# Cross attention: scores over 96 or 104 full rows of zero-padded key tiles instead of four groups of 24 rows

## The chip, the cores and the metric

The kernel runs on one core of a Trainium2 chip. The metric is the device time of one execution in microseconds (us); lower is better. A core has TensorE (PE; its weight loads are listed as PEld), VectorE (DVE), ScalarE (ACT), GpSimd (POOL) and SyncE (SP), which here only issues DMAs. The engines run their own instruction streams and wait for each other on semaphores.

## The reference, cut to what matters

The program is a two-layer decoder block on x of shape (4, 256, 256). Each layer adds three residual branches: attention, cross attention, feed-forward. The change touches one branch, the cross attention of the second layer:

```python
q = apply_axial_rope((x @ Wq).reshape(b, n, 32, 8), pos)        # 32 heads of 8 dimensions
k = apply_axial_rope((ctx @ Wk).reshape(b, 256, 32, 8), pos)
w = softmax(einsum('bqhd,bkhd->bhqk', q, k) / sqrt(8))          # 4 batches, 256 x 256 scores a head
x = x + einsum('bhqk,bkhd->bqhd', w, v).reshape(b, n, 256) @ Wout + bout
```

## The kernel before, in words

`program` runs the six branches one after the other. `cross_attention` (from L1994) is the fifth. Its work:

**Preparation.** SP loads weights. PE computes angles (L2097: matmuls with only 2 contracted rows), V (L2101), the transposes of the layer norm (L234), then the projections of Q and K (L2114, L2117). DVE and ACT make the sine and cosine tables (L2289 to L2295, L2243); DVE multiplies (L2309, L2310), POOL adds the two halves of the rotation (L2379), ACT and DVE split each value into a high and a low part of the one-pass float type F32R (L2252, L2302). The products q·k are kept exact enough by contracting three terms for each dimension: high·high, high·low, low·high. So a head of 8 dimensions contracts 24 rows (`ROWS`).

**Slabs.** Four heads form a slab (`HEADS` = 4, `SLABS` = 8). SP writes the split values to the DRAM scratch `scr_s` (L2079) and reads them back (L2085) so that head j of each slab lies at partitions 32j to 32j+24 of the tiles `qs` and `ks`, which hold all eight slabs. This goes in three batches: slab 0, slabs 1 to 3, slabs 4 to 7. One batch is 6 writes and 8 reads; the reads wait until the writes of their batch have landed.

**The loop.** A step is one slab and one batch element: `STEPS` = 32, numbered n = 4·slab + b. For each step:

- `scores` (L2134): 8 matmuls of 24 rows x 128 weights against 256 columns, in two halves u of two heads each. DVE takes the row maxima from PSUM (`maxima`, L2323), and splits them in two parts (L2334, L2336).
- `turn_maxima` (L2146): two transposes bring the maxima to rows; ACT copies them to `max_row` (L2267).
- `turned_scores` (L2159, L2162): for each head and half of the keys the transposed scores, a 24-row matmul, and then a 2-row matmul of ones against the maxima, which subtracts the maximum in PSUM. ACT takes the exponentials (L2259).
- `mix` (L2175): the exponentials against V and a column of ones, 9 columns a head, the four heads side by side in four column groups. Two steps share one PSUM bank; after every second step ACT copies it (L2270), PE transposes it (`turn_outputs`, L2185) and DVE divides (L2345, L2350).

The order on PE is written out by hand and is a software pipeline over n: scores(n, 0); heads 0 and 1 of turned_scores(n-2); turn_maxima(n-1); scores(n, 1); head 2; on odd n from 5 turn_outputs; head 3; mix(n-3). ACT and DVE have matching orders. PE starts a batch's first step when its reads have landed.

Then att is transposed (L2216), multiplied by Wout (L2222) and added to x (L2367).

Of the kernel before, what the change touches and what calls it, by code (L numbers as in the profile page):

```python
# [12 lines left out]
F32 = mybir.dt.float32  # L13
I32 = mybir.dt.int32
ALU = mybir.AluOpType
# [3 lines left out]
P = 128  # L19
B, T, DIM = 4, 256, 256  # L20
TOK = B * T
# [1972 lines left out]
def cross_attention(nc, K):  # L1994
# [5 lines left out]
    STEPS = SLABS * B  # L2000
    ROWS = 3 * XHD
    with ExitStack() as ctx:
        t = Tools(nc, ctx, "y_")
# [13 lines left out]
        r1, r2 = ([t.sb(f"rot{i}_{j}", [P, 512]) for j in range(2)] for i in range(2))  # L2017
        qs, ks = (t.sb(n, [P, SLABS, TOK], F32R) for n in ("qs", "ks"))
        v9 = t.sb("v9", [P, NT, XH, XHD + 1])
        nmax = [t.sb(f"nmax{i}", [P, HEADS, NC]) for i in range(2)]  # L2020
        split = [t.sb(f"split{i}", [P, NC, P], F32R) for i in range(2)]
        max_row = [t.sb(f"max_row{i}", [P, T], F32R) for i in range(2)]
        ones_r = t.sb("ones_r", [P, P], F32R)
        eT = [[a[:, half * NC * T:(half + 1) * NC * T] for a in two for half in range(2)] for two in (angle, whole)]
# [11 lines left out]
        slab_out = t.sem("slab_out")  # L2036
        slab_in = [t.sem(f"slab_in{n}") for n in range(3)]
        s_full = [t.sem(f"s_full{u}") for u in range(2)]
        maxed = [t.sem(f"maxed{u}") for u in range(2)]
# [4 lines left out]
                               "out_t", "out_sb", "y_done", "added", "high", "low"))  # L2044
        prep, o_zero, hi_done, split_ready, m_full, row_ready, mix_done, o_copied, o_turned, shared, scaled = (
            t.sem(s) for s in ("prep", "o_zero", "hi_done", "split_ready", "m_full", "row_ready", "mix_done",
                               "o_copied", "o_turned", "shared", "scaled"))
# [5 lines left out]
        hs = lambda half: slice(half * 512, (half + 1) * 512)  # L2053
        group = lambda a, j, n: a[32 * j:32 * j + n]
        BATCHES = ((0, 1), (1, 4), (4, 8))
# [5 lines left out]
        def _(sp):  # L2061
# [8 lines left out]
            sp.dma_start(bout[:, :], broadcast(K["bout1"], 0, P)).then_inc(loaded[3], 16)  # L2070
            sp.dma_start(wout[:, :, :], K["Wout1"].rearrange("(k p) n -> p k n", p=P)).then_inc(loaded[3], 16)
            for n, (first, last) in enumerate(BATCHES):
                k, rows = first // HEADS, slice(32 * (first % HEADS), 32 * (last - 1) % P + 32)
                if first % HEADS == 0:
                    sp.wait_ge(high, 4 * (k + 1))
                    sp.wait_ge(low, 4 * (k + 1))
                for kind, order in enumerate(PARTS):
                    for x, part in enumerate(order):
                        sp.dma_start(staged[kind, 32 * first:32 * last, x, :],  # L2079
                                     (qhl, khl)[kind][part][rows, k, :].bitcast(F32)).then_inc(slab_out, 16)  # L2080
                sp.wait_ge(slab_out, 96 * (n + 1))
                for kind, slabs in enumerate((qs, ks)):
                    for j in range(HEADS):
                        source = staged[kind].rearrange("(s j r) x t -> j (r x) s t", j=HEADS, r=XHD)
                        sp.dma_start(group(slabs, j, ROWS)[:, first:last, :].bitcast(F32), source[j, :, first:last, :]  # L2085
                                     ).then_inc(slab_in[n], 16)
            for k, n in enumerate((32, 32, 64, 32)):
                sp.wait_ge(loaded[k], n)
            for n in range(len(BATCHES)):
                sp.wait_ge(slab_in[n], 128)  # L2090

        @block.tensor
        def _(pe):
# [27 lines left out]
            pe.wait_ge(prep, 2)  # L2121
            pe.wait_ge(o_zero, 2)

            def scores(n, u):

                s, b = divmod(n, B)
                for i, (first, last) in enumerate(BATCHES):
                    if (s, b, u) == (first, 0, 0):
                        pe.wait_ge(slab_in[i], 128)
                if n:  # L2130
                    pe.wait_ge(maxed[u], n)
                for c in range(NC):
                    for j in (2 * u, 2 * u + 1):
                        last = pe.matmul(sbanks[j][:, c * T:(c + 1) * T],  # L2134
                                         group(qs, j, ROWS)[:, s, b * T + c * P:b * T + (c + 1) * P],
                                         group(ks, j, ROWS)[:, s, b * T:(b + 1) * T], start=True, stop=True,
                                         skip_group_check=True)
                last.then_inc(s_full[u], 1)
# [10 lines left out]
            def turned_scores(n, j):  # L2149

                s, b = divmod(n, B)
                bank = turned[j % 2]
                used = 2 * n + j // 2
                if used:
                    pe.wait_ge(expd[j % 2], used)
                if j == 0:
                    pe.wait_ge(row_ready, n + 1)
                for ck in range(NC):
                    pe.matmul(bank[:, ck * T:(ck + 1) * T], group(ks, j, ROWS)[:, s, b * T + ck * P:b * T + (ck + 1) * P],  # L2159
                              group(qs, j, ROWS)[:, s, b * T:(b + 1) * T], start=True, stop=False,  # L2160
                              skip_group_check=True)
                    last = pe.matmul(bank[:, ck * T:(ck + 1) * T], group(ones_r, j, 2)[:, :],  # L2162
                                     group(max_row[n % 2], j, 2)[:, :], start=False, stop=True, skip_group_check=True)
                last.then_inc(t_full[j % 2], 1)
# [63 lines left out]
        def _(act):  # L2228
# [32 lines left out]
            for n in range(STEPS + 5):  # L2261
# [3 lines left out]
                if 0 <= n - 1 < STEPS:  # L2265
                    act.wait_ge(m_full, n)
                    act.activation(max_row[(n - 1) % 2][:, :], misc[:, 0:T], ACT.Copy).then_inc(row_ready, 1)  # L2267
                if finished(n):
# [12 lines left out]
        def _(dve):  # L2281
# [34 lines left out]
            dve.memset(mixed[:, :], 0.0).then_inc(o_zero, 1)  # L2316
            dve.tensor_copy(ones_r[:, :], K["ones"][:, :]).then_inc(o_zero, 1)
            dve.wait_ge(prep, 2)
# [8 lines left out]
            def split_maxima(n):  # L2327

                to = split[n % 2][:, :, :].rearrange("p c (j r) -> p j c r", r=32)
                for u in range(2):  # L2330
# [40 lines left out]
        def _(pool):  # L2371
            pool.memset(v9[:, :, :, XHD], 1.0).then_inc(prep, 1)
            for i in range(2):
                last = pool.memset(split[i][:, :, :].bitcast(F32), 0.0)
            last.then_inc(prep, 1)
            ln.gpsimd(pool)
            for n, (kind, k, half) in enumerate(ROT):
                pool.wait_ge(rot_read, n + 1)
                pool.tensor_tensor((qT, kT)[kind][:, k, hs(half)], r1[n % 2][:, :], r2[n % 2][:, :], ALU.add  # L2379
                                   ).then_inc(roted, 1)  # L2380
            pool.wait_ge(loaded[3], 32)
            for c in range(2):
# [319 lines left out]
```

## Time and profile before

| | |
|---|---|
| device time, median of 3 runs | 2440.23 us (2440.04 to 2440.66) |
| device time of the profiled execution | 2439.5 us |
| span of the profiled execution, first to last instruction | 2437.7 us |
| PE busy | 2159.3 us, 89% of the span |
| DVE, ACT, POOL busy | 1516.2, 1211.6, 650.5 us |
| mean granted TensorE clock | 0.90 of full speed |

Times in the trace count from the start of the span. Cross attention runs from about 2063 to 2356 us, its loop from 2110.45 us. A line of a timeline gives start, duration, engine, source line, operation, tiles and shapes ("24*128" is 24 rows x 128 weight columns); xN merges N neighbours of one kind, and a bracket gives the engine's idle time before it and what ended it. "PEclk" is the granted TensorE clock: 1.00 is 2.4 GHz and 0.50 is 1.2 GHz, the two levels that occur.

### The profile page before, as it was taken

Reading aid. Unit: us, or ns where it says so; the run is one execution under the profiler, and the core shown is the slowest. Engines: PE = TensorE matmul, PEld = TensorE weight load, DVE = VectorE, ACT = ScalarE, POOL = GpSimd, SP = SyncE. Lnnn points to the kernel's source line nnn. Section 1 sums busy time; section 2 is a strip of 40 time slices with the busy share of each in tenths; the row PEclk is TensorE's granted clock in tenths of the full one; section 3 lists DMA queues with packets and bytes.
Section 4 is the critical chain, followed back from the end, with each engine's and each line's share of the span. In section 5 each row is a group of like instructions: output and inputs, shape, how many; then the busy total and the mean of one; then the engine's idle time right before and its main releaser. Section 6 shows DMA issues by size and latency. Waiting matters only on the chain. (4 is left out here: it accounts for less than half of the span.)

```text
span 2437.7 us, 37330 instructions
## 1 busy us (share of the span) xinstructions
PE 2159.3 (89%) x13108; PEld 1734.5 (71%) x13108; DVE 1516.2 (62%) x2701; ACT 1211.6 (50%) x2713; POOL 650.5 (27%) x396
## 2 busy tenths in 40 slices
PE   4799999999999999999999886699969998699977
PEld 2588778778777877877877885488856665366646
DVE  6756865866785686686678523655456665644443
ACT  4365556565566565656556543233325554344332
POOL 0333442442343244243234401000023332200010
PEclk8799999999999999999999897799989999755569
DMA  3111101201210110120120000211000101430010
GB/s 107 47 25 57 44 23 58 61 8 55 61 44 24 57 44 24 57 61 9 55 61 18 5 10 11 61 50 49 15 24 26 26 26 37 124 84 1 1 39 18
DMA packets 148383, 98.16 MB, mean 40 GB/s; under 512 B 85924, under 2 KB 123814, under 8 KB 148200
## 3 DMA queue, kind: packets, MB, share of 16 engines
q1 hardware_dynamic: 148200, 95.81, 14.1%
q8 instruction: 104, 1.70, 0.3%
q14 instruction: 79, 0.65, 0.1%
HBM read 84.10 MB, written 11.67 MB: 39 GB/s over the span
## 5 line engine op out<-in xcount | busy, mean ns | idle before, releaser
L753 ACT ACTIVATE d_padded<-d_f 64x256 f32<-64x256 f32 x512 | 194.3, 379 | 231.7 <-PE d_f L585 220.9
L786 ACT ACTIVATE d_KX<-d_y 128x512 f32<-128x512 f32 x256 | 152.9, 597 | 150.5 <-PE d_y L647 150.5
L1120 POOL TENSOR_TENSOR d_fb<-d_fb,k_minus_half 128x8 f32<-128x8 f32 x32 | 53.7, 1679 | 523.9 <-DVE d_fb L979 523.9
L2323 DVE TENSOR_REDUCE y_nmax<-y_s 128x4 f32<-128x1024 f32 x64 | 78.3, 1225 | 109.7 <-PE y_s L2134 109.7
L609 PE MATMUL d_f<-a_w_z,k_xnT 128*128 128x256 f32 x512 | 120.6, 390 | 17.4 <-ACT d_z L766 12.8
L609 PEld LDWEIGHTS d_f<-a_w_z,k_xnT 128*128 128x128 f32 x512 | 96.4, 193 | 47.8 <-ACT d_z L766 18.4
L1138 POOL TENSOR_TENSOR d_at<-d_E,d_KX 128x512 f32<-128x512 f32 x64 | 121.7, 1932 | 4.9 <-DVE d_KX L1006 4.9
L1036 DVE TENSOR_TENSOR d_prod<-d_inv,d_prob 128x1 f32<-128x1 f32 (+14 forms) x240 | 112.4, 468 | 12.5 <-DMA d_prob<-scr_d 4.8
L631 PE MATMUL d_w<-d_w_out,d_ogT 128*128 128x256 f32 x512 | 116.7, 387 | 0.6
L585 PE MATMUL d_f<-a_w_v,d_quarters 128*128 128x512 f32 x256 | 116.9, 600 | 0.0
L1057 DVE TENSOR_TENSOR d_nLT<-d_w,d_z 128x512 f32<-128x512 f32 x32 | 22.1, 692 | 148.0 <-PE d_w L640 147.6
L631 PEld LDWEIGHTS d_w<-d_w_out,d_ogT 128*128 128x128 f32 x512 | 98.1, 194 | 15.7 <-issue 2.5
L1079 DVE TENSOR_TENSOR d_nLT<-d_w,d_nL 128x512 f32<-128x512 f32 x32 | 22.0, 688 | 129.5 <-PE d_w L640 129.5
L1104 POOL TENSOR_TENSOR d_M<-d_kT 128x512 f32<-128x512 f32 x32 | 48.3, 1530 | 189.0 <-ACT d_kT L761 189.0
L1127 POOL TENSOR_TENSOR d_L2T<-d_nLT,d_fo 128x512 f32<-128x512 f32 x64 | 92.7, 1469 | 5.8 <-DVE d_fo L984 5.8
L1143 POOL TENSOR_TENSOR d_C<-d_M,k_off_blocks 128x512 f32<-128x512 f32 x64 | 93.1, 1481 | 2.5 <-DVE d_M L1017 2.5
L879 DVE SCALAR_TENSOR_TENSOR d_vT<-d_padded,d_tap,d_vT 128x1024 f32<-128x1024 f32 x64 | 92.1, 1440 | 2.3
L585 PEld LDWEIGHTS d_f<-a_w_v,d_quarters 128*128 128x128 f32 x256 | 45.7, 189 | 61.7 <-issue 37.3
L1104 POOL TENSOR_TENSOR d_M<-d_qT 128x512 f32<-128x512 f32 x32 | 50.2, 1589 | 146.9 <-ACT d_qT L761 146.9
L805 ACT ACTIVATE d_junk<-d_nLT 128x128 f32<-128x128 f32 x256 | 79.0, 309 | 13.7 <-DVE d_nLT L1082 5.2
L640 PE MATMUL d_w<-d_TdT,d_C 128*128 128x128 f32 x512 | 71.0, 283 | 16.5 <-DMA d_TdT<-scr_t 16.5
L640 PE MATMUL d_w<-d_KX,d_at 128*128 128x128 f32 x512 | 64.7, 280 | 23.5 <-issue 23.5
(432 smaller groups left out, 6013.9 us busy)
## 6 DMA issues: line engine op xcount, KB each, us to landing
d_g_row<-g_rows SPq DMA_DIRECT2D x32, 512.0 KB, 4.6
a_w_k<-W_qkvz SPq DMA_DIRECT2D x16, 512.0 KB, 5.1
a_w_q<-W_qkvz SPq DMA_DIRECT2D x16, 512.0 KB, 6.0
a_w_v<-W_qkvz SPq DMA_DIRECT2D x16, 512.0 KB, 7.0
a_w_z<-W_qkvz SPq DMA_DIRECT2D x16, 256.0 KB, 3.3
d_w_out<-W_out SPq DMA_DIRECT2D x16, 256.0 KB, 2.9
f_w<-W1T SPq DMA_DIRECT2D x22, 128.0 KB, 2.2
f_w<-W3T SPq DMA_DIRECT2D x22, 128.0 KB, 2.3
```

The costliest lines, as they stand in the source:

```text
L585: last = pe.matmul(bank[:, :], own, w_in[min(j, 2)][:, k, :], start=(k == 0), stop=(k == KC - 1))
L609: last = pe.matmul(front.bank(s, f)[:, i * 256:(i + 1) * 256], xnT[:, k, columns(2 * j + i)], w_in[3][:, k, :], start=(k == 0), stop=(k == ...
L631: last = pe.matmul(work.bank(s, base + YO + j)[:, i * 256:(i + 1) * 256], unit(ogT[2 * c + a], b), w_out[:, a, :], start=(a == 0), stop=(a ...
L640: last = pe.matmul(unit(work.bank(s, u), b), lhsT(b), rhs(b), start=True, stop=True)
L753: last = act.activation(padded[j % NCB][64 * half:64 * (half + 1), 2 * (f % 2) + i, TAPS - 1:], front.bank(s, f)[64 * i:64 * (i + 1), half ...
L786: act.activation(out[:, :], ybank[a][:, :], ACT.Copy).then_inc(y_read[a], 1)
L879: link(dve.scalar_tensor_tensor(out=y, in0=src[:, :, k:k + T], scalar=w[:, j, k:k + 1], in1=y, op0=ALU.mult, op1=ALU.add))
L1036: ch.link(dve.tensor_tensor(prod[:, 0:i, 0:i], inv[:, 0:i, 0:i], broadcast(prob[:, i, 0:i], 1, i), ALU.mult))
L1104: pool.tensor_tensor(sq[j][half][:, :], v, v, ALU.mult).then_inc(sq_done, 1)
L1127: pool.tensor_tensor(tile4(ufac[g]), tile4(usil[g]), col4(fo[:, g % 2, :], g // 2), ALU.mult).then_inc(uf_ready, 1)
L1138: pool.tensor_tensor(at[g][:, :], E[g][:, :], KQm[c][:, :], ALU.mult).then_inc(at_ready, 1)
L1143: pool.tensor_tensor(tile4(C[g]), tile4(M[g]), over(K["off_blocks"]), ALU.mult).then_inc(c_ready, 1)
```

## The change

- `ks`, `max_row` and `ones_r` go. Keys lie in `km[i][j]`: for each of two slabs in turn (i) and each head (j) a whole tile of 128 partitions, in which only rows 24j to 24j+24 hold keys. The other rows are zero, except two rows from 96 on (96+2j and 97+2j), which are one.
- `qs` holds the four heads of a slab at partitions 0 to 96 without gaps, and rows 96 to 104 are for the maxima of the four heads, two rows each. ACT writes them there (L2267 before), and `split_maxima` puts them at columns 96 to 104.
- `scores` contracts 96 rows (`MAX`): all four heads' queries against the tile of one head. `turned_scores` contracts 104 rows (`ALL`), which adds the maxima in the same matmul: the 2-row matmul goes.
- POOL fills the eight `km` tiles in `clear_keys` (a per-partition mask times ones, 128 x 1024 each): four of them ahead of its rotations, four behind them and ahead of the additions of `bout`.
- SP reads `qs` with one DMA a batch, and the keys slab by slab in `load_keys`, four DMAs of 96 KB each. Slabs 0 and 1 go with the first two batches. Slabs 2 to 7 follow the third batch, each after the last turned_scores of the slab two before.

```diff
+    MAX = HEADS * ROWS
+    ALL = MAX + 2 * HEADS
...
-        qs, ks = (t.sb(n, [P, SLABS, TOK], F32R) for n in ("qs", "ks"))
+        qs = t.sb("qs", [P, SLABS, TOK], F32R)
+        km = [[t.sb(f"km{i}_{j}", [P, TOK], F32R) for j in range(HEADS)] for i in range(2)]
+        max_rows = t.sb("max_rows", [P, HEADS])
...
-        max_row = [t.sb(f"max_row{i}", [P, T], F32R) for i in range(2)]
-        ones_r = t.sb("ones_r", [P, P], F32R)
...
+            def load_keys(s):
+
+                sp.wait_ge(km_clear[s % 2], HEADS)
+                for j in range(HEADS):
+                    sp.dma_start(km[s % 2][j][j * ROWS:(j + 1) * ROWS, :].bitcast(F32),
+                                 staged[1].rearrange("(h r) x t -> h (r x) t", r=XHD)[HEADS * s + j]
+                                 ).then_inc(km_in[s % 2], 16)
...
-                for kind, slabs in enumerate((qs, ks)):
-                    for j in range(HEADS):
-                        source = staged[kind].rearrange("(s j r) x t -> j (r x) s t", j=HEADS, r=XHD)
-                        sp.dma_start(group(slabs, j, ROWS)[:, first:last, :].bitcast(F32), source[j, :, first:last, :]
-                                     ).then_inc(slab_in[n], 16)
+                sp.dma_start(qs[0:MAX, first:last, :].bitcast(F32),
+                             staged[0].rearrange("(s f) x t -> (f x) s t", s=SLABS)[:, first:last, :]
+                             ).then_inc(slab_in[n], 16)
+                if n < 2:
+                    load_keys(n)
+            for s in range(2, SLABS):
+                for k in range(2):
+                    sp.wait_ge(t_full[k], 2 * B * (s - 1))
+                load_keys(s)
...
-            pe.wait_ge(o_zero, 2)
+            pe.wait_ge(o_zero, 1)
...
+                if b == 0 and u == 0:
+                    pe.wait_ge(km_in[s % 2], 16 * HEADS * (s // 2 + 1))
...
-                for c in range(NC):
-                    for j in (2 * u, 2 * u + 1):
+                for j in (2 * u, 2 * u + 1):
+                    for c in range(NC):
                         last = pe.matmul(sbanks[j][:, c * T:(c + 1) * T],
-                                         group(qs, j, ROWS)[:, s, b * T + c * P:b * T + (c + 1) * P],
-                                         group(ks, j, ROWS)[:, s, b * T:(b + 1) * T], start=True, stop=True,
+                                         qs[0:MAX, s, b * T + c * P:b * T + (c + 1) * P],
+                                         km[s % 2][j][0:MAX, b * T:(b + 1) * T], start=True, stop=True,
                                          skip_group_check=True)
...
-                    pe.matmul(bank[:, ck * T:(ck + 1) * T], group(ks, j, ROWS)[:, s, b * T + ck * P:b * T + (ck + 1) * P],
-                              group(qs, j, ROWS)[:, s, b * T:(b + 1) * T], start=True, stop=False,
-                              skip_group_check=True)
-                    last = pe.matmul(bank[:, ck * T:(ck + 1) * T], group(ones_r, j, 2)[:, :],
-                                     group(max_row[n % 2], j, 2)[:, :], start=False, stop=True, skip_group_check=True)
+                    last = pe.matmul(bank[:, ck * T:(ck + 1) * T],
+                                     km[s % 2][j][0:ALL, b * T + ck * P:b * T + (ck + 1) * P],
+                                     qs[0:ALL, s, b * T:(b + 1) * T], start=True, stop=True, skip_group_check=True)
...
-                    act.activation(max_row[(n - 1) % 2][:, :], misc[:, 0:T], ACT.Copy).then_inc(row_ready, 1)
+                    s, b = divmod(n - 1, B)
+                    act.activation(qs[MAX:ALL, s, b * T:(b + 1) * T], misc[MAX:ALL, 0:T], ACT.Copy
+                                   ).then_inc(row_ready, 1)
...
-            dve.tensor_copy(ones_r[:, :], K["ones"][:, :]).then_inc(o_zero, 1)
...
-                to = split[n % 2][:, :, :].rearrange("p c (j r) -> p j c r", r=32)
+                to = split[n % 2][:, :, MAX:ALL].rearrange("p c (j x) -> p j c x", x=2)
...
+            ident = K["ident"][:, MAX:ALL].rearrange("p (j x) -> p j x", x=2)
+            pool.tensor_tensor(max_rows[:, :], ident[:, :, 0], ident[:, :, 1], ALU.add).then_inc(rows_made, 1)
+            pool.wait_ge(rows_made, 1)
+            def clear_keys(i):
+
+                for j in range(HEADS):
+                    pool.tensor_scalar(km[i][j][:, :].rearrange("p (n t) -> p n t", t=P),
+                                       broadcast(K["ones"][:, :], 1, TOK // P), max_rows[:, j:j + 1], None, ALU.mult
+                                       ).then_inc(km_clear[i], 1)
+
             ln.gpsimd(pool)
+            clear_keys(0)
             for n, (kind, k, half) in enumerate(ROT):
...
+            clear_keys(1)
             pool.wait_ge(loaded[3], 32)
```

## Rows read from the trace of the kernel before

**Rows 1.** The page: busy tenths of PE and granted clock, 40 equal slices.

```profile
PE   4799999999999999999999886699969998699977
...
PEclk8799999999999999999999897799989999755569
```

**Rows 2.** Windows of all engines: busy us, instructions; granted clock, DMA share, GB/s.

```profile
1600.00:1650.00 50.00, 50.00 (x283) 42.13 (x283) 28.31 (x45) 18.42 (x30) 0.00 (x0) 1.00 0.16 46
1900.00:1950.00 50.00, 46.40 (x263) 34.16 (x262) 32.48 (x34) 27.34 (x80) 20.63 (x10) 1.00 0.09 24
2065.00:2072.00 7.00, 7.00 (x8) 2.48 (x8) 5.17 (x23) 1.97 (x3) 1.64 (x1) 0.50 0.83 264
2072.00:2074.60 2.60, 2.60 (x7) 2.04 (x7) 2.53 (x3) 0.60 (x1) 0.00 (x0) 0.50 0.00 0
2074.80:2083.00 8.20, 7.60 (x35) 4.99 (x33) 5.53 (x7) 5.47 (x11) 0.00 (x0) 0.99 0.01 2
2160.28:2174.18 13.90, 13.90 (x93) 9.02 (x90) 6.21 (x11) 5.49 (x11) 0.00 (x0) 0.50 0.02 5
2132.48:2327.08 194.60, 194.60 (x1233) 126.22 (x1233) 87.00 (x154) 76.90 (x154) 0.00 (x0) 0.50 0.11 28
2327.08:2343.43 16.35, 14.12 (x95) 8.07 (x91) 1.23 (x6) 5.82 (x11) 0.00 (x0) 0.57 0.00 1
```

**Rows 3.** Timeline of PE, one step of the loop without turn_outputs.

```profile
2229.78 0.79 PE L2134 MATMUL y_s<-y_ks,y_qs 24*128 24x256 f32 x4
2230.37 0.58 PE L2159 MATMUL y_t<-y_qs,y_ks 24*128 24x256 f32 x2
2230.59 0.58 PE L2162 MATMUL y_t<-y_max_row,y_ones_r 2*128 2x256 f32 x2
...
2231.53 0.69 PE L2146 MATMUL y_m<-k_ident,y_split 128*128 128x128 f32 x2
2232.14 0.79 PE L2134 MATMUL y_s<-y_ks,y_qs 24*128 24x256 f32 x4
2232.74 0.58 PE L2159 MATMUL y_t<-y_qs,y_ks 24*128 24x256 f32 x2
...
2233.89 1.90 PE L2175 MATMUL y_o<-y_whole,y_v 128*9 128x256 f32 x16
2235.72 0.58 PE L2134 MATMUL y_s<-y_ks,y_qs 24*128 24x256 f32 x2
```

**Rows 4.** Timeline of PE, full-row F32R matmuls in the experts; transposes in the preparation.

```profile
1758.43 0.28 PE L1183 MATMUL f_out<-f_swh,f_g_h 128*128 128x256 f32 x1
...
1759.74 0.28 PE L1185 MATMUL f_out<-f_swh,f_g_l 128*128 128x256 f32 x1
...
2077.09 2.19 PE L234 MATMUL y_s<-k_ident,y_xn 128*128 128x128 f32 x16
```

**Rows 5.** Timeline of ACT in a step with turn_outputs.

```profile
2223.50 1.08 ACT L2259 ACTIVATE y_whole<-y_t 128x512 f32<-128x512 f32 x2 [2.49 <-PE y_t L2162]
...
2224.73 0.62 ACT L2270 ACTIVATE y_oT<-y_o 128x512 f32<-128x512 f32 x1
```

**Rows 6.** Timeline of POOL, DVE and PE ahead of the loop.

```profile
2084.59 2.50 POOL L2379 TENSOR_TENSOR y_kT<-y_rot 128x512 f32<-128x512 f32 x2 [16.05 <-DVE y_rot L2310]
...
2105.02 5.08 POOL L2383 TENSOR_TENSOR k_xs<-k_xs,y_bout 128x1024 f32<-128x1024 f32 x2
...
2105.76 2.15 DVE L2302 SCALAR_TENSOR_TENSOR y_qhl<-y_qT,y_qhl 128x512 fp32r<-128x512 f32 x1 [1.82 <-ACT y_qhl L2252]
...
2108.41 1.78 DVE L2317 CAST y_ones_r<-k_ones 128x128 fp32r<-128x128 f32 x1
...
2110.45 0.81 PE L2134 MATMUL y_s<-y_ks,y_qs 24*128 24x256 f32 x8 [8.43 <-DVE y_ones_r L2317]
```

**Rows 7.** Timeline of SP's DMA issues; group of scores by line, idle before it.

```profile
2115.59 1.55 SPq L2085 DMA_DIRECT2D y_qs<-scr_s  x4
...
2139.77 1.56 SPq L2085 DMA_DIRECT2D y_qs<-scr_s  x4
...
L2134 PE MATMUL y_s<-y_ks,y_qs 24*128 24x256 f32 x224 | 44.4, 493 | 6.1 <-DMA y_ks<-scr_s 6.1
```

More of the change, by code:

```diff
@@ L2037, in cross_attention @@
         slab_in = [t.sem(f"slab_in{n}") for n in range(3)]
+        km_clear = [t.sem(f"km_clear{i}") for i in range(2)]
+        km_in = [t.sem(f"km_in{i}") for i in range(2)]
         s_full = [t.sem(f"s_full{u}") for u in range(2)]
@@ L2044, in cross_attention @@
                                "out_t", "out_sb", "y_done", "added", "high", "low"))
-        prep, o_zero, hi_done, split_ready, m_full, row_ready, mix_done, o_copied, o_turned, shared, scaled = (
-            t.sem(s) for s in ("prep", "o_zero", "hi_done", "split_ready", "m_full", "row_ready", "mix_done",
+        prep, rows_made, o_zero, hi_done, split_ready, m_full, row_ready, mix_done, o_copied, o_turned, shared, scaled = (
+            t.sem(s) for s in ("prep", "rows_made", "o_zero", "hi_done", "split_ready", "m_full", "row_ready", "mix_done",
                                "o_copied", "o_turned", "shared", "scaled"))
@@ L2053, in cross_attention @@
         hs = lambda half: slice(half * 512, (half + 1) * 512)
-        group = lambda a, j, n: a[32 * j:32 * j + n]
         BATCHES = ((0, 1), (1, 4), (4, 8))
@@ L2089, in _ @@
             for n in range(len(BATCHES)):
-                sp.wait_ge(slab_in[n], 128)
+                sp.wait_ge(slab_in[n], 16)
+            for i in range(2):
+                sp.wait_ge(km_in[i], 16 * HEADS * SLABS // 2)
         @block.tensor
@@ L2128, in scores @@
                     if (s, b, u) == (first, 0, 0):
-                        pe.wait_ge(slab_in[i], 128)
+                        pe.wait_ge(slab_in[i], 16)
+                if b == 0 and u == 0:
+                    pe.wait_ge(km_in[s % 2], 16 * HEADS * (s // 2 + 1))
                 if n:
                     pe.wait_ge(maxed[u], n)
-                for c in range(NC):
-                    for j in (2 * u, 2 * u + 1):
+                for j in (2 * u, 2 * u + 1):
+                    for c in range(NC):
                         last = pe.matmul(sbanks[j][:, c * T:(c + 1) * T],
-                                         group(qs, j, ROWS)[:, s, b * T + c * P:b * T + (c + 1) * P],
-                                         group(ks, j, ROWS)[:, s, b * T:(b + 1) * T], start=True, stop=True,
+                                         qs[0:MAX, s, b * T + c * P:b * T + (c + 1) * P],
+                                         km[s % 2][j][0:MAX, b * T:(b + 1) * T], start=True, stop=True,
                                          skip_group_check=True)
```

## The prediction, on record before the changed kernel ran

> **What bounds the kernel now.** I read the page's 40 slices first. PE is busy nearly everywhere, so what PE waits for matters little; but the clock row falls to 5 in slices 36 to 38, where the loop of cross attention runs, although PE shows 9 there [rows 1]. Next the windows. From step 4 to step 31 of the loop PE is busy 194.60 of 194.60 us, and all of it at a granted clock of 0.50, 1.2 GHz. Two steps take 13.90 us (5.94 and 7.96), in which DVE is busy 6.21 and ACT 5.49 [rows 2]. So PE bounds this stage, at half its clock, and DVE and ACT have more than half of their time free. The third view is PE's timeline of one step: the pieces follow each other without a wait: scores 0.59 us (2229.78 to 2230.37), two heads of turned_scores 1.16, two transposes 0.61, scores 0.60, two heads 1.15, mix 1.83; 5.94 in all [rows 3].
>
> Why is the clock low? Idle time isn't the reason, as PE has none. What differs is how many rows the matmuls use. The experts (128 rows) run at 1.00 with PE busy throughout, the latent attention (128 rows) at 1.00 with PE busy 46.4 of 50 us. In the preparation of this stage eight matmuls of 2 rows fill 7.00 of 7.00 us at 0.50; then full-row matmuls start at 2072, and from 2074.8 the clock is 0.99 [rows 2]. Before it rose, PE had been just as busy, but with 2 rows. In the loop the one-pass matmuls have 24 or 2 rows [rows 3].
>
> **The change: TensorE.** In each step 8 matmuls of 24 rows become 8 of 96, and 8 of 24 with 8 of 2 become 8 of 104. Only mix keeps its form (128 rows already). I take it that the clock then goes to 1.00 for most of the loop, as it did behind 2072.
>
> Durations at 1.00: a full-row F32R matmul of 256 columns, each with its own weight load, takes (1759.74 − 1758.43) / 11 = 0.12 us from start to start and ends 0.28 after its start; a transpose of 128 columns 2.19 / 16 = 0.14 [rows 4]. mix holds PE 1.83 us at 0.50 [rows 3], so some 0.95 at 1.00, plus 0.15 for the last one-pass matmul to leave the array ahead of it (my estimate, half the 0.3 or so at 0.50).
>
> A step without turn_outputs: 16 x 0.12 + 2 x 0.14 + 1.1 = 3.3 us, and nothing has to wait long: the first exponential of a step starts some 0.9 us in (five matmuls of scores and head 0 at 0.12, then the last one's 0.28), the second ends at 2.0 (the pair takes 1.08 [rows 5]), head 3 goes at 2.05 and mix ends at 3.4.
>
> A step with turn_outputs gets a wait that PE's slow clock hid. The outputs are copied by ACT behind two exponentials and the maxima: from the first exponential to the copy's end 2223.50 to 2225.35 is 1.85 us [rows 5]. So the copy ends at 0.9 + 1.85 = 2.8 us of the step, while PE would be there at 2.0. Then four transposes 0.55, head 3 0.24 and 0.15, mix about 1.0: 4.8 us.
>
> Two steps: 3.4 + 4.8 = 8.2 us, over DVE's 6.2 and ACT's 5.5, so no engine becomes the bound; the chain over ACT does. In the 0.8 us of that wait the array has nothing, so I expect the clock to fall now and then, for a few us each. At 0.50 two steps take: 16 x 0.21 (the pitch of 2230.37 to 2230.59 [rows 3]) + 0.5 + 1.9 = 5.8, and with 1.85 us of ACT behind a first exponential at 1.5, then 0.85 + 0.43 + 0.1 + 1.83, 6.6 to 6.8: 12.6 us. That is below 13.90 too, because the 2-row matmuls go. Bounds for the likeliest case: 8.2 (never low) and 9.6 (low for a third of the work); I take 8.8, nearer to the first since most of each pair is dense. Steps 4 to 31 are 14 pairs: 14 x (13.90 − 8.8) = 71 us gained (60 to 80).
>
> The drain from 2327.08 takes 16.35 us at 0.57 [rows 2]. It has waits on ACT in it; I take 11 us, a gain of 5 (2 to 7).
>
> **The preparation.** `ones_r` goes. PE's first scores waited for it until 2110.45; that cast took 1.78 us, as POOL's additions held it up [rows 6]: 2 us gained at most, if the first reads have landed by then.
>
> The four fills ahead of POOL's rotations lie in a gap of 16.05 us [rows 6], so for POOL alone they are free. No row shows this operation: POOL took 1.25 us for 512 columns (2.50 for two) and 2.54 for 1024 with two inputs (5.08 for two) [rows 6], so the four take 5 to 10 us. But DVE makes the angles in that gap (5.53 us busy in 8.20 [rows 2]), and DVE's SBUF operations and POOL's hold each other up here: L2302 took 2.15 us where POOL's addition had begun before it [rows 6]. Bounds: 0 if the fills and DVE don't meet, 8 us if DVE stands for all of them. I take 4 later. Net with `ones_r`: the loop starts 2 us later (−2 to +6).
>
> The four fills behind the rotations delay only the additions of `bout`, which nothing needs before the end, and the keys of slab 1, whose DMAs come behind writes that take until 2115.59 [rows 7]: nothing, unless the fills take over 2.5 us each.
>
> **The DMAs.** Slab 1: before, its batch's reads were issued at 2115.59 and PE stood still for 6.1 us until 2132.48 [rows 2, 7], 16.9 us for 2.3 MB (8 reads of 3 slabs of 96 KB). Now 1.15 + 0.39 MB are ahead of slab 1: two thirds, 11 us, and the issue comes some 3 us later (prologue +4, three issues fewer −1). So step 4 starts at about 2129.5, 3 us earlier than before.
>
> Slab 2 is new on the path. Its keys can't be issued before the third batch's `qs`, and that waits for the third batch's writes (2139.77 before [rows 7], about the same now). `qs` is 1.57 MB; the second batch's own rate, 2.3 MB in 16.9 us beside the writes of the third, gives the slow bound, 11 us, and twice that rate the quick one, 6 us; the keys another 1.5 to 3. They land at 2147 to 2154; step 8 would be due at 2129.5 + 2 x 8.8 = 2147. A wait of 0 to 7 us; I take 3.5. Slabs 3 to 7 have two steps (over 8 us) from the release of their tiles to their first use, against four issues (1.6 us) and some 3 us of transfer: hidden. If the cover is gone, the price is that of slab 2, six times less one.
>
> **The sum** against the profiled execution, 2439.5 us (its span 2437.7 and 1.8 around it; 0.03% under the median): slab 1 −3 (the later loop start is inside it), pairs −71, slab 2 +3.5, drain −5: −75.5, so 2364 us. The likeliest case's own range is 2345 to 2390.
>
> **A rule that speaks against it.** The Trainium skill, "TensorE: Matmul & The Clock Gate", Part 1, says that sustained PE activity releases the clock and idle gaps bring it down. By that rule the loop before, with PE busy 194.60 of 194.60 us, should have had 2.4 GHz; the trace disagrees with 0.50. By the rule the change would leave the clock where it is, and the sum would be the first rival's. Part 3 of that page holds that small contractions should be packed at 32-row places to run at the same time, and that a weight load overlaps a running matmul only where the row groups differ. By that, full-row tiles lose twice. The experts disagree on the second point: 12 full-row matmuls, each with its own load, start 0.12 us apart [rows 4].
>
> **Rivals.**
> 1. The clock stays at 0.50, since something else in the loop keeps it low (mix's 9 columns or the transposes, which remain). For: both are half of a step. Against: the transposes at 2077.09 are in the stretch of 0.99. Time: 14 x (13.90 − 12.6) = 18 us gained, with slab 1 −3: 2439.5 − 21 = 2419 us; slab 2's wait vanishes as step 8 comes later. Chance 0.11.
> 2. The clock swings between its levels at each pair, because of the wait in the step with turn_outputs. For: that wait is real. Against: at 0.50 the wait is nearly gone and PE dense again. Half and half: a pair of (8.2 + 12.6) / 2 = 10.4 us, 49 gained in the pairs, 53 in all with slab 1, the drain and slab 2: 2386; up to 2405 if the low level has the upper hand. Chance 0.11.
> 3. Slower: the clock stays at 0.50, and the weight loads are no longer hidden. Now the loads go to row groups that don't run; with full rows every load meets a running matmul. At 0.50 the margin is 1.3 us a pair, so it decides from 1.3 / 32 = 0.04 us of unhidden load a matmul. If each stood for half of its pitch, 0.1 us, a pair took 12.6 + 3.2 = 15.8: 14 x 1.9 = 27 us more, 2463 us with slab 1. Against: the experts' 0.12 us [rows 4]. Chance 0.04.
> 4. The slab reads become the bound: each of slabs 2 to 7 waits 5 us: 6 x 5 − 3.5 = 26 more than my sum: 2390, still inside the second rival's times; I count it there.
>
> **The numbers.** Likeliest 0.74, 2364 us. A measurement can tell 0.2%, 4.9 us. Faster 0.94 (likeliest and rivals 1, 2), same 0.02, slower 0.04. The range 2343 to 2402 takes in the likeliest and most of the second rival; it leaves out the first, the third and a little at either end, together some 0.18.
>
> **What would show it right or wrong.** The granted clock between steps 4 and 31: near 1.00 with short falls, or 0.50. The pitch of a step with and without turn_outputs: 4.8 and 3.4 us. The matmuls of L2134's successor starting 0.12 us apart (0.21 would be the low clock, more would be unhidden loads). PE's idle time at slab 2 put down to the keys' DMA, 0 to 7 us, and none at slabs 3 to 7. DVE's angle chain stretched by POOL's fills. The prediction falls if the clock doesn't move, or if PE waits at every slab.

## The result and the profile after

The changed kernel takes 2358.84 us (median of 4 runs, 2355.50 to 2362.02) against 2440.14 us (2438.54 to 2440.66) before: ratio 0.9668, 95% interval 0.9651 to 0.9684. The forecast was 2364 us, faster. The profiled execution took 2362.02 us, 2360.3 of it span.

The page first, PE's busy tenths and its granted clock in 40 slices:

```profile
PE   5699999999999999899999987579996999878867
...
PEclk9789999999999999999999999789997999979988
```

Before, the clock row fell to 5 in slices 36 to 38, inside the loop, with PE at 9 [rows 1]. A slice is 59.0 us now, and the two that lie inside the loop, 37 and 38 (2124 to 2242 us), show 9 and 9, though PE is less busy there (8 and 8). The windows give the numbers behind it: steps 0 to 3 up to the rise of the clock, steps 4 to 31, a pair of steps of the steady loop, the stretch behind the wait for slab 2, and the drain, in which no new scores start (columns as in [rows 2]):

```profile
2115.28:2131.40 16.12, 12.06 (x52) 11.18 (x53) 12.47 (x14) 5.67 (x10) 12.81 (x5) 0.50 0.84 241
2132.75:2255.76 123.01, 106.54 (x1013) 79.80 (x1009) 85.88 (x156) 79.73 (x154) 0.00 (x0) 0.99 0.17 50
2173.65:2182.22 8.57, 7.51 (x76) 5.59 (x72) 6.12 (x12) 5.69 (x12) 0.00 (x0) 1.00 0.18 50
...
2151.90:2155.30 3.40, 3.40 (x17) 3.40 (x17) 1.59 (x2) 1.46 (x3) 0.00 (x0) 0.50 0.00 0
...
2255.76:2265.90 10.14, 7.44 (x79) 4.33 (x75) 1.23 (x6) 5.81 (x11) 0.00 (x0) 1.00 0.01 2
```

Steps 4 to 31 took 194.60 us at 0.50 [rows 2]; they take 123.01 at 0.99. A pair of steps is 8.57 us instead of 13.90. DVE's and ACT's work in a pair is what it was (6.12 and 5.69), so nothing was taken from them. PE's timeline of one such pair:

```profile
2182.22 0.74 PE L2153 MATMUL y_s<-y_km,y_qs 96*128 96x256 f32 x4
2182.80 0.65 PE L2178 MATMUL y_t<-y_qs,y_km 104*128 104x256 f32 x4
2183.28 0.38 PE L2165 MATMUL y_m<-k_ident,y_split 128*128 128x128 f32 x2
2183.42 0.72 PE L2153 MATMUL y_s<-y_km,y_qs 96*128 96x256 f32 x4
2183.97 0.42 PE L2178 MATMUL y_t<-y_qs,y_km 104*128 104x256 f32 x2
2185.45 0.63 PE L2202 MATMUL y_m<-k_ident,y_oT 128*128 128x128 f32 x4 [1.05 <-ACT y_oT L2289]
2185.83 0.48 PE L2178 MATMUL y_t<-y_qs,y_km 104*128 104x256 f32 x2
2186.24 1.05 PE L2192 MATMUL y_o<-y_angle,y_v 128*9 128x256 f32 x16
2187.22 0.74 PE L2153 MATMUL y_s<-y_km,y_qs 96*128 96x256 f32 x4
...
2189.81 1.05 PE L2192 MATMUL y_o<-y_whole,y_v 128*9 128x256 f32 x16
2190.79 0.39 PE L2153 MATMUL y_s<-y_km,y_qs 96*128 96x256 f32 x1
```

The step with `turn_outputs` takes 5.00 us (2182.22 to 2187.22), the other 3.57. Four matmuls of 104 rows take 0.48 us, 0.12 each. The one wait of the pair is 1.05 us, for ACT's copy of the mixed outputs. PE's waits over the whole loop, by the line that waited (total, times, longest):

```profile
PE y_m L2202 <- ACT y_oT L2289: 14.7, 14, 1.1
PE y_s L2153 <- DMA y_km<-scr_s: 7.9, 2, 6.1
PE y_m L2165 <- DVE y_split L2354: 3.5, 2, 3.1
```

The second line is 6.1 us ahead of the first scores and 1.7 at slab 2; slab 1 and slabs 3 to 7 have none. To add it all up I take the stage from its first DMA to the first DMA of the next stage, in the queue of SP: 2063.28 and 2356.76 before, and after

```profile
2065.01 0.31 SPq L2065 DMA_DIRECT2D y_posT<-posT  x1
...
2278.24 0.40 SPq L2461 DMA_DIRECT2D m_gu_i<-wq_gateT  x1
```

The stage took 293.48 us and takes 213.23:

| part | before | after | change |
|---|---|---|---|
| first DMA to first scores | 47.17 | 50.27 | +3.1 |
| steps 0 to 3 | 22.03 | 17.47 | −4.6 |
| steps 4 to 31 | 194.60 | 123.01 | −71.6 |
| drain, as in [rows 2] | 16.35 | 10.14 | −6.2 |
| to the next stage's first DMA | 13.33 | 12.34 | −1.0 |

That is −80.2 in the stage. The rest of the program took 2.8 us more in this execution, so the span fell by 77.4.

### The profile page after: what moved, and what is told of

Read it like the earlier page. It is cut to its first block and busy times, and to the rows that moved or that the text cites. A ratio compares the mean times of both kernels' runs of the same rounds, so it can differ in the third digit from the quotient of the medians.

```text
span 2360.3 us, 36850 instructions
## 1 busy us (share of the span) xinstructions
PE 2068.6 (88%) x12852; PEld 1689.3 (72%) x12852; DVE 1521.5 (64%) x2700; ACT 1214.2 (51%) x2713; POOL 672.6 (28%) x405
## 5 line engine op out<-in xcount | busy, mean ns | idle before, releaser
L1973 POOL TENSOR_TENSOR l_e<-l_e,l_inv 128x512 f32<-128x512 f32 (+1 forms) x32 | 47.0, 1468 | 144.1 <-DVE l_inv L1937 137.5
```

## The experiments

The theory: the loop ran at 1.2 GHz because its matmuls used few rows of the array, and what the change brings is the clock. Rivals: the gain comes from having fewer matmuls, or the clock is set by something else in the loop. The kernel before, run beside the experiments, had medians of 2436.9 to 2439.0 us. Each ratio is to those runs.

**1. Only the number of rows: `e1_rows24`.** The changed kernel with the contraction cut to 24 rows; same instructions, same order. It leaves the other heads' keys and the maxima out of the sums.

```diff
-  qs[0:MAX, s, ...], km[s % 2][j][0:MAX, ...]     # scores
+  qs[0:ROWS, s, ...], km[s % 2][j][0:ROWS, ...]
-  km[s % 2][j][0:ALL, ...], qs[0:ALL, s, ...]     # turned scores
+  km[s % 2][j][0:ROWS, ...], qs[0:ROWS, s, ...]
```

> The changed kernel with the same tiles, DMAs, fills, number and order of matmuls, but scores and turned_scores contract only rows 0 to 24 of the tiles (so the keys of heads 1 to 3 and the maxima are left out of the contraction). Theory: the granted clock of the loop follows how many rows of the array the matmuls use. Then the loop is back at 0.50, two steps take about 12.6 us in place of the 8.57 that the changed kernel shows, and the time is 14 x 4.0 + some 4 of the drain over 2359 us: about 2419 us (2405 to 2428). Rival: the clock rose because the stream on TensorE has fewer and larger instructions of one tile shape. Then the clock stays near 1.00 and the time at 2359 us (2354 to 2364).

2435.4 us, ratio 0.9987 (0.9971 to 1.0004): the whole gain is gone. A pair of steps in the windows, and the start of a step on PE:

```profile
2164.48:2178.72 14.24, 14.24 (x74) 9.36 (x74) 6.11 (x11) 5.80 (x11) 0.00 (x0) 0.50 0.09 29
```

```profile
2164.01 1.22 PE L2153 MATMUL y_s<-y_km,y_qs 24*128 24x256 f32 x4
2165.03 1.05 PE L2178 MATMUL y_t<-y_qs,y_km 24*128 24x256 f32 x4
2166.01 0.69 PE L2165 MATMUL y_m<-k_ident,y_split 128*128 128x128 f32 x2
```

And the kernel after in its first steps, before its clock rose:

```profile
2130.04 1.20 PE L2153 MATMUL y_s<-y_km,y_qs 96*128 96x256 f32 x4
2131.04 0.81 PE L2178 MATMUL y_t<-y_qs,y_km 104*128 104x256 f32 x4
```

The clock is back at 0.50. At that clock four matmuls follow each other as fast with 24 rows (1.02 us, 2164.01 to 2165.03) as with 96 (1.00, 2130.04 to 2131.04), and only with 96 did the clock rise. So the number of rows decides here, and the theory holds as far as this pair of runs goes. The price was a miss: a pair is 14.24 us, not 12.6. Where four matmuls take 1.02 us, before, four took 0.59 [rows 3]. At the same clock and with as many rows, the kernel before was quicker, and the two differ in where the heads lie: there at rows 32 apart, here all at row 0. That agrees with what the Trainium skill, "TensorE: Matmul & The Clock Gate", Part 3, says of small contractions packed at 32-row places, which run together. The full-row tiles give that overlap up. Without the clock, eight matmuls a step fewer don't quite pay for it in the loop: 14.24 us a pair against 13.90.

**2. Full rows for the maxima alone: `e2_wide_maxima`.** The kernel before, with its 2-row matmul widened to 128 rows by masks; `oT` has one buffer instead of two, for space.

```diff
-  ones_r = t.sb("ones_r", [P, P], F32R)
+  ones_r = [t.sb(f"ones_r{j}", [P, P], F32R) for j in range(HEADS)]
-  group(ones_r, j, 2)[:, :], group(max_row[n % 2], j, 2)[:, :]
+  ones_r[j][:, :], max_row[n % 2][:, :]
```

> The kernel before, with one thing changed: the 2-row matmul against the maxima contracts 128 rows (four tiles of ones in two rows each, the whole of max_row). Work on TensorE isn't less than before, and the 24-row matmuls and the slabs stay. Theory: the clock follows the rows in use, so it rises to near 1.00 in the loop; the time then depends on what the change between 24-row and 128-row matmuls costs at each of 16 places a step: two steps of 9.5 us if nothing (2378 us) up to 14 us if each waits for the one ahead to end (2441 us). Rival: the gain of the change came from leaving out the 2-row matmuls and the clock rose as a consequence of another thing; then the clock stays at 0.50 here and the time is 2440 us or more. The granted clock decides, not the time.

2582.25 us, ratio 1.0585 (1.0554 to 1.0617), and the clock stayed low. One window of 200 us, and PE's timeline:

```profile
2200.00:2400.00 200.00, 200.00 (x753) 112.51 (x752) 53.89 (x96) 49.25 (x94) 0.00 (x0) 0.50 0.00 1
```

```profile
2230.17 0.41 PE L2159 MATMUL y_t<-y_qs,y_ks 24*128 24x256 f32 x1
2230.51 0.58 PE L2162 MATMUL y_t<-y_max_row,y_ones_r 128*128 128x256 f32 x1
2231.02 0.58 PE L2159 MATMUL y_t<-y_qs,y_ks 24*128 24x256 f32 x1
2231.53 0.58 PE L2162 MATMUL y_t<-y_max_row,y_ones_r 128*128 128x256 f32 x1
```

A miss for the theory as I had put it, that eight full-row matmuls a step raise the clock. Matmuls of 24 and of 128 rows in turn start 0.51 us apart; of one height they start 0.25 apart at this clock (1.02 / 4 in the first experiment). The Trainium skill, "TensorEngine Tiling (Array Packing)", Tiling Modes, says that a change of tiling mode drains TensorE, and the 0.51 us agree. PE counts as busy for 200.00 of 200.00 us while half of each 0.51 us goes to the change. So full rows that alternate with flat ones did not raise the clock; here they were a third of the matmuls of scores and turned scores.

**3. The maxima as a matmul of their own: `e5_maxima_apart`.** The changed kernel, 96 rows of keys and then the 8 rows of the maxima into the same bank.

```diff
-  last = pe.matmul(bank[...], km[s % 2][j][0:ALL, ...], qs[0:ALL, ...], start=True, stop=True)
+  pe.matmul(bank[...], km[s % 2][j][0:MAX, ...], qs[0:MAX, ...], start=True, stop=False)
+  last = pe.matmul(bank[...], km[s % 2][j][MAX:ALL, ...], qs[MAX:ALL, ...], start=False, stop=True)
```

> The kernel after, but the turned scores are two matmuls again: 96 rows of keys and queries, then the 8 rows of the maxima added to the same bank, so 16 matmuls a step where the changed kernel has 8. It prices the merge alone. Theory (the merge removes matmuls that are of another shape, and a change of shape costs about half of the 0.51 us seen at 0.50 in the run with widened maxima): at a granted clock of 1.00 sixteen matmuls that alternate take about 0.25 us each, 4 us a step instead of 1; over 32 steps about 100 us more, near 2450 (2420 to 2490), and if TensorE, now mostly between shapes, falls back to 0.50, near 2600. Rival (only the number of matmuls counts, the shape is free): eight more at the 0.12 us of the changed loop, 1.0 us a step, 31 us in all, near 2390 with the clock at 1.00.

2610.02 us, ratio 1.0706 (1.0688 to 1.0724).

```profile
2123.61:2481.00 357.39, 357.39 (x1263) 214.23 (x1266) 89.72 (x158) 88.82 (x160) 0.00 (x0) 0.50 0.06 19
```

```profile
2211.31 0.58 PE L2181 MATMUL y_t<-y_qs,y_km 8*128 8x256 f32 x1
2211.82 0.58 PE L2178 MATMUL y_t<-y_qs,y_km 96*128 96x256 f32 x1
2212.33 0.58 PE L2181 MATMUL y_t<-y_qs,y_km 8*128 8x256 f32 x1
```

The second branch of what was expected came true. Zero-padded keys with the maxima left apart would have cost 7%: 0.51 us a matmul again, and a clock of 0.50 for the whole loop although two of three of these matmuls have 96 rows. Putting the maxima into the same matmul is what makes the turned scores one dense stream.

**4. Half the rows: `e6_rows64`.** As the first, with `0:64`; the sums again leave out what lies behind.

> The kernel after, with scores and turned scores contracted over rows 0 to 63 only (the keys of heads 2 in part and 3, and the maxima, are left out of the sums). Same instructions, same order, nothing else changed. The granted clock at 24 rows was 0.50 and at 96 and 104 rows 1.00. If rows decide by degree and half an array is enough, the loop stays at 1.00, steps stay 3.57 and 5.00 and the time is 2359 (2350 to 2366). If half an array counts as little, the loop stays at 0.50 and the time is that of the 24 rows, near 2435; between them the clock swings within the loop and the time lies near 2390.

2415.85 us, ratio 0.9911 (0.9894 to 0.9927): between the two, later than the 2390 I had named for a swinging clock. From step 3 to the beginning of the last step, and two stretches of that:

```profile
2122.60:2296.00 173.40, 168.99 (x1020) 112.05 (x1020) 87.48 (x155) 82.74 (x159) 0.00 (x0) 0.64 0.14 43
2159.80:2204.20 44.40, 44.40 (x233) 28.57 (x226) 18.51 (x35) 17.94 (x34) 0.00 (x0) 0.50 0.07 19
2142.70:2159.80 17.10, 15.63 (x140) 10.97 (x136) 12.08 (x22) 10.85 (x22) 0.00 (x0) 1.00 0.06 20
```

The clock swings, 0.64 in the mean: 44.4 us at 0.50 with PE never idle, and 17.1 at 1.00 with it idle for 1.5. So rows count by degree, and it isn't idle time that goes with the low clock here.

**5. The copy ahead of the exponentials: `e3_copy_first`.** On the changed kernel, ACT copies the mixed outputs first in a step.

```diff
+  if finished(n): (wait mix_done, copy mixed to oT)
   exponentials(n - 2, 0)
   exponentials(n - 2, 1)
   (copy of the maxima)
-  if finished(n): (wait mix_done, copy mixed to oT)
```

> The changed kernel, with ACT's copy of the mixed outputs moved ahead of the step's exponentials. Theory: in every second step PE waits about 1.05 us for that copy (14.7 us in all in the trace of the changed kernel), a wait that the slow clock hid before; the copy's input is ready at the end of the step before, so ahead of the exponentials it falls into ACT's idle time. Two steps then take some 7.5 to 7.6 us in place of 8.57, and the time is 13 to 16 us less than 2359: 2343 to 2346 us. Rival: the copy only pushes the exponentials back by its 0.6 us, head 2 and head 3 then wait for them, and the time stays within 4 us of 2359.

2349.53 us, ratio 0.9629 (0.9598 to 0.9659). A pair falls from 8.57 to 8.00 us, not to 7.5. PE's waits show why:

```profile
PE y_m L2202 <- ACT y_qs L2288: 6.7, 14, 0.5
```

The 1.05 us wait was two behind each other. When the copy is early, the same transposes wait 0.48 us for ACT to have read the maxima from the bank that they share.

**6. The fills on ACT: `e4_fills_act`.** The eight fills leave POOL.

```diff
-  pool.tensor_scalar(km[i][j]..., broadcast(K["ones"]...), max_rows[:, j:j + 1], None, ALU.mult)
+  act.activation(km[i][j]..., broadcast(K["ones"]...), ACT.Copy, scale=max_rows[:, j:j + 1])
```

> The changed kernel, with the eight fills of the key tiles on ACT (four ahead of the layer norm's copies, four behind the rotations) in place of POOL. Theory: on POOL each fill takes 2.8 to 3 us and keeps DVE from its SBUF operands: the angle chain grew by 5 us, and at the start of the loop the split of the maxima stood 3 us behind the fills and the additions. On ACT they take some 1 us each beside DVE. The first scores start 3 to 5 us earlier, and the time is 4 to 8 us less: 2351 to 2355 us. Rival: the start of the loop is set by the slab DMAs; then step 8 waits longer for its keys and the time stays within 2 us of 2359.

2350.29 us, ratio 0.9642 (0.9611 to 0.9674). First the changed kernel, POOL's timeline (the fills, then the additions of `bout`) and then DVE's:

```profile
2070.32 11.89 POOL L2400 TENSOR_SCALAR y_km<-k_ones,y_max_rows 128x1024 fp32r<-128x1024 f32 x4
...
2112.16 11.30 POOL L2400 TENSOR_SCALAR y_km<-k_ones,y_max_rows 128x1024 fp32r<-128x1024 f32 x4
2123.43 4.65 POOL L2413 TENSOR_TENSOR k_xs<-k_xs,y_bout 128x1024 f32<-128x1024 f32 x2
```

```profile
2070.38 5.80 DVE L220 TENSOR_SCALAR y_xn<-k_xs,y_ln_mv,y_ln_rstd 128x256 f32<-128x256 f32 x8 [1.83 <-POOL y_ln_rstd L225]
...
2119.06 0.17 DVE L2352 CAST y_split<-y_nmax 128x8 fp32r<-128x8 f32 x1
2119.27 0.17 DVE L2354 TENSOR_TENSOR y_split<-y_nmax,y_split 128x8 fp32r<-128x8 f32 x1
...
2122.41 1.08 DVE L2352 CAST y_split<-y_nmax 128x8 fp32r<-128x8 f32 x1
2123.53 2.27 DVE L2354 TENSOR_TENSOR y_split<-y_nmax,y_split 128x8 fp32r<-128x8 f32 x1
```

And in this experiment the first four fills on ACT, and DVE's normalisations:

```profile
2069.58 4.26 ACT L2260 ACTIVATE y_km<-k_ones,y_max_rows 128x1024 fp32r<-128x1024 f32 x4
```

```profile
2065.32 2.67 DVE L220 TENSOR_SCALAR y_xn<-k_xs,y_ln_mv,y_ln_rstd 128x256 f32<-128x256 f32 x8 [1.76 <-POOL y_ln_rstd L225]
```

The four take 4.26 us on ACT instead of 11.89, and the eight normalisations return to 2.67 us. The first scores start 45.53 us into the stage instead of 50.27. POOL's second four fills cost too, against what I had said. The split of step 2 took 1.08 and 2.27 us where it takes 0.17 each in the steady loop, and PE waited 3.1 us for it. The first of its two operations ended with the last fill (2123.49 and 2123.46). The second, the longer, stood beside an addition of `bout` (POOL's from 2123.43), which the fills had pushed back into the loop; before, POOL began the additions ahead of the loop, at 2105.02 [rows 6]. Step 4 starts 60.96 us into the stage instead of 67.74.

**7. Both edits: `e7_both`.**

> The kernel after with both edits: the fills of the zero-padded keys on ScalarE, and the copy of the mixed outputs ahead of the step's exponentials. Theory (the two stand at different places, one ahead of the loop, one in each odd step, so they add): 2359 less 8.5 and less 9.2, near 2341 (2336 to 2347), steps of 3.57 and 4.43. Rival (ScalarE's second four fills come late into the loop's first steps or the copy shifts the maxima's copy further): no better than either alone, 2349 to 2351.

2346.86 us, ratio 0.9621 (0.9605 to 0.9637), not 2341. The stage takes 201.26 us, 12.0 less than after, where the two edits alone took off 8.5 and 6.7. The difference is slab 2:

```profile
PE y_s L2153 <- DMA y_km<-scr_s: 4.0, 1, 4.0
```

This wait was 1.7 us; the loop had become faster than the reads that feed it, and from the end of the longer wait on the clock was at 0.50 for 6.8 us (2144.4 to 2151.2).

**8. The outputs turned last: `e8_turn_last`.** As the seventh, and on PE `turn_outputs` stands behind `mix`.

> As the run with both edits, and in addition TensorE turns the mixed outputs behind the mix of the step instead of ahead of its fourth head, so that the 0.48 us wait for ScalarE's copy of the maxima falls behind 1.2 us of other matmuls. Theory (that wait is what is left of the odd step's excess): the odd step falls from 4.43 to about 3.95, 14 to 15 steps, 7 us less, near 2334 (2330 to 2339). Rival (VectorE then normalises later, the next step's turned maxima wait for the shared bank, and the wait only moves): near 2341, pair 8.0 unchanged.

2340.00 us, ratio 0.9595 (0.9579 to 0.9611). A pair takes 7.53 us and PE is never idle in it:

```profile
2165.71:2173.24 7.53, 7.53 (x75) 5.59 (x74) 5.97 (x11) 5.69 (x11) 0.00 (x0) 1.00 0.14 46
```

The wait did not move on. The 4.9 us at slab 2 took back a part.

**9. Slab 2's keys earlier: `e9_keys_ahead`, and alone: `e10_keys_ahead_alone`.** SP issues them ahead of the wait for the third batch's writes and ahead of that batch's 1536 KB of queries; the ninth on top of the eighth, the tenth on the kernel after.

```diff
+  if n == 2:
+      for i in range(2):
+          sp.wait_ge(t_full[i], 2 * B)
+      load_keys(2)
   sp.wait_ge(slab_out, 96 * (n + 1))
   (read of qs for the batch)
-  for s in range(2, SLABS):
+  for s in range(3, SLABS):
```

> As the run that turns the outputs last, and SyncE reads slab 2's keys behind the last batch's writes but ahead of the wait for them and ahead of the 1536 KB read of the queries of slabs 4 to 7. Theory (that read of the queries, 9.6 us on the queue, is what held slab 2's keys back when the loop became faster: the wait was 1.8 us in the kernel after, 4.0 with two edits and 4.9 with three): the wait of 4.9 us falls under 1.5, the slow step behind it (5.97 for 3.98) goes with the fall of the clock, 5 to 7 us in all, near 2334 (2331 to 2337). Rival (the wait is the read of the keys itself, released by slab 0's last turned scores and too long for the three steps left): the wait stays at 3 to 5 us, near 2339; or the late queries now stop slab 4, and the time is 2340 or more.

> The kernel after with this order of slab 2's reads alone. Theory: the 1.8 us wait at slab 2 and the 3.4 us at 0.50 around it go, step 7 falls from 6.8 to 5.0: 2 us less, near 2357, just outside what can be measured. Rival (the wait there is for the keys' own read): no change, 2359.

The ninth: 2331.28 us, ratio 0.9557 (0.9541 to 0.9573). Steps 4 to 31 in its windows:

```profile
2124.98:2230.40 105.42, 105.42 (x1007) 78.31 (x1008) 83.16 (x151) 79.69 (x154) 0.00 (x0) 1.00 0.21 63
```

The wait is gone and no slab has another. PE bounds the loop again, at the full clock. SP's queue in the kernel after, and in the ninth:

```profile
2140.08 0.34 SPq L2093 DMA_DIRECT2D y_qs<-scr_s  x1
```

```profile
2131.23 1.68 SPq L2079 DMA_DIRECT2D y_km<-scr_s  x4
2133.64 0.33 SPq L2097 DMA_DIRECT2D y_qs<-scr_s  x1
```

In the kernel after, slab 2's keys went out at 2140.52, behind the queries; step 8 was due at 2149.94, 9.4 us later, and PE had them at 2151.68, after 11.2 us. In the ninth they had been read when step 8 came at 2140.03, only 8.8 us after their issue. So the queries ahead of them held them back, and the rival falls. The tenth: 2354.84 us, ratio 0.9665 (0.9641 to 0.9689). Its step 7 lasts 5.0 instead of 6.8 us and the wait is gone, but the stage is only 1.4 us shorter (211.80), less than the measurement can tell. In this execution the clock rose at 2129.05, 20.0 us after the first scores instead of 16.1, and step 4 took 4.35 us instead of 3.57.

## Why the prediction was right, step by step

- **The clock.** That it would rise was right, and the first experiment shows that the rows do it. They are not all of it: with a third and with two thirds of the matmuls of scores and turned scores at full height, but in turn with flat ones, it stayed at 0.50 (second and third experiments). That the change also left no flat ones among them, by merging the maxima, was luck as far as the forecast goes, which named the rows alone. The short falls that I had put into each pair (8.2 of the pieces, 8.8 taken) didn't come: in the steady loop the clock is 1.00 although PE idles 1.05 us in each pair. It fell only at slab 2, for 3.4 us.
- **The pair.** 3.57 and 5.00 us instead of 3.4 and 4.8. The mechanism of the wait was right, its size 1.05 instead of 0.8 us; the eighth experiment, with neither it nor the bank's wait behind it, has no idle time left in a pair (7.53 us). Of 8.8 us for a pair, 8.57 were measured: 14 x 0.23 = 3.2 us more gained than forecast. The figure is near by two errors that cancel: the pieces and the wait were 0.4 us too small, and the 0.6 us for falls of the clock wasn't needed.
- **The merge of the maxima.** I counted it as eight matmuls fewer. That was its smaller part: apart, they take the clock away and the time goes to 2610 us.
- **The fills.** Mis-sized: 2.9 us each instead of 1.25 to 2.5. DVE's chain from the first normalisation to the angles' end went from 11.95 to 17.08 us, 5.1 instead of 4. The loop's start came 3.1 us later instead of 2. For the second four I had named 2.5 us each as the point from which they cost; they passed it, and SP waited 1.3 us. I had also taken it that they "delay only the additions of `bout`", and that this costs nothing: pushed into the loop, these ran beside the split of step 2, and PE waited 3.1 us for it (sixth experiment).
- **Slab 1 and slab 2.** Step 4 starts 1.5 us earlier within the stage (69.20 to 67.74), not 3. I had taken its start to be set by the reads of slab 1; PE had no wait for them, so its own first steps set it, with the 3.1 us for the split among them. At slab 2 the wait was 1.7 us and the low clock behind it cost 1.3 (4.83 instead of 3.57 us for step 8): 3.0, forecast 3.5. Slabs 3 to 7 are hidden, as said.
- **The drain.** 6.2 us gained, forecast 5.
- **The total.** Against the forecast the terms came out by +1.5 (start of step 4), −3.6 (pairs, 74.6 against 71), −0.5 (slab 2), −1.2 (drain) and −1.0 us (to the next stage), and the rest of the program, which the sum left out, by +2.8 in this execution. That 2364 us lies 2 us from the profiled 2362.02 is in part that these cancel.
- **The first rival's price.** It stood on a pitch of 0.21 us at the low clock. Measured in the first experiment, full tiles are 0.25 apart, so without the clock the time is 2435 us, no change, and not 2419. The 0.04 us more a matmul are as much as the third rival had named for the point where the gain at 0.50 is used up; whether they are weight loads that aren't hidden, no run shows. The Trainium skill's rule that small contractions should be packed ("TensorE: Matmul & The Clock Gate", Part 3) fits at 0.50, where four packed ones took 0.59 us against 1.02; the clock outweighed it.
- **The rule on PE's activity.** The Trainium skill's rule that activity releases the clock ("TensorE: Matmul & The Clock Gate", Part 1) doesn't fit these runs: PE was busy without a gap at 0.50 in the first, second and third experiments. Its other half, that idle time brings the clock down, isn't refuted: the one fall in the loop after came behind the 1.7 us wait at slab 2, while the waits of 1.05 us in the steady loop brought none.
- **Weight loads.** They were hidden at full rows and the full clock, as the forecast took it: 0.12 us a matmul, as the experts had shown [rows 4].

What stays open is why a stream of two heights in turn keeps the clock down. The runs show 24 rows at 0.50, 64 swinging, 96 and 104 at 1.00, and full rows that alternate with flat ones at 0.50 again. The first experiment changes the rows alone, at the same spacing; in the second and third there are flat matmuls in the stream and 0.26 us is lost at each change of height, and no run separates the two.

## What to carry to other kernels

A PE that is busy throughout can still run at half its clock: look at the granted clock of a stage before counting its matmuls, and see whether its small contractions can become one dense stream that uses most of the array's rows. Once the clock doubles, the waits that the slow engine had hidden appear one behind another (a copy late in ACT's order, a shared bank, a read queued behind a larger one), and each was worth 7 to 9 us in the order in which they were removed here. Initialisation on an engine that seems idle isn't free when a busy one works beside it, and it pushes that engine's later work to where it may collide.

## What the runs showed of the hardware

- Matmuls of different heights in turn start 0.51 us apart at 1.2 GHz (24 with 128 rows, 8 with 96), against 0.25 for one height.
- At the low clock the height of a matmul made no difference to its time: four took 1.02 us with 24 rows (first experiment), and 1.00 with 96 in the first steps of the kernel after, before its clock rose (2130.04 to 2131.04).
- POOL's fill of 128x1024 with one scalar per row took 2.8 to 3.0 us (four in 11.30 and in 11.89), ACT's 1.07 (four in 4.26). Beside POOL's, DVE's eight 128x256 operations took 5.80 us instead of 2.67. A 128x8 subtraction beside POOL's addition of 128x1024 took 2.27 instead of 0.17.
- The Trainium skill, "SBUF — State Buffer", on SBUF's two separate sides, has DVE and GpSimd share a pair of ports that one of them holds for a whole instruction. The trace agrees in part: that subtraction ended at 2125.80, about when POOL's first addition did (two take 4.65 us from 2123.43). But beside POOL's unbroken fills (2112.16 to 2123.46) the same subtraction for step 1, and the cast ahead of it, took 0.17 us each, at 2119.27 and 2119.06.
